# Half of the expert parts summed by TensorE instead of VectorE, and another order of loads

### What does this kernel compute?

```python
topk_w, topk_i = jax.lax.top_k(scores, 6)
...
routed = jnp.einsum('tef,efd,te->td', act, wd, combine)   # sum over the six chosen experts
shared = jax.nn.silu(h @ sg) * (h @ su) @ sd
x = x + tanh(g_ffn[0]) * (routed + shared)
x = x + tanh(g_xattn[1]) * _L1_xattn_ref(_layernorm(x), ctx, ...)
```

### What does the change do?

Odd tiles no longer go through VectorE's reduction: TensorE multiplies their six parts by the identity and accumulates them in a PSUM bank, and VectorE adds that bank to x. Two such sums stand ahead of TensorE's wait for the raw weights, each later one ahead of the two weight banks of its step. In the load queue the parts now come first; x comes in four pieces, each behind the parts of tiles 1, 5, 9 and 13, and the shared rows in pairs behind the second tile's parts. The sums use banks 2 and 3, so the norm's transposes have two banks instead of four, and the turned rank-16 factors lie in banks 5 to 7.

```diff
-        norm = norm_parts(nc, ctx, c, name, range(4), beside.ahead, added=beside.added)
+        norm = norm_parts(nc, ctx, c, name, range(2), beside.ahead, added=beside.added)
...
+    sum_bank = lambda t: c.ps[:, 2 + t // 2 % 2, 0:D]
...
     def sync(sp):
-        for ch in range(4):
-            sp.dma_start(c.X[:, 4 * ch:4 * ch + 4, :], c.x_dram[4 * ch:4 * ch + 4].rearrange("t p d -> p t d")).then_inc(x_back, 16)
-
         def load(t):
             if t >= RING:
                 sp.wait_ge(added, t - RING + 1)
             sp.dma_start(parts_in[:, t % RING, :, :].rearrange("p j d -> p (j d)"),
                          c.yt_dram[TOP * P * t:TOP * P * (t + 1), :].rearrange("(p j) d -> p (j d)", j=TOP)).then_inc(gathered[t % RING], 16)
-            sp.dma_start(shared[:, t % RING, :], c.shared_dram[t]).then_inc(gathered[t % RING], 16)
+            if t % 4 == 1:
+                ch = t // 4
+                sp.dma_start(c.X[:, 4 * ch:4 * ch + 4, :], c.x_dram[4 * ch:4 * ch + 4].rearrange("t p d -> p t d")).then_inc(shared_back[0], 16)
+            if t % 2 == 1:
+                for u in (t - 1, t):
+                    sp.dma_start(shared[:, u % RING, :], c.shared_dram[u]).then_inc(shared_back[t // 2 % 2], 16)
...
         def add(s):
-            for t in (2 * s, 2 * s + 1):
...
-                nc.vector.tensor_reduce(summed[:, t % 2, :], parts_in[:, t % RING, :, :].rearrange("p j d -> p d j"),
-                                        AX.X, ALU.add).then_inc(part_sum, 1)
...
+            t = 2 * s
+            dve.wait_ge(gathered[t % RING], 16 * (t // RING + 1))
+            if s >= 2:
+                dve.wait_ge(added, 2 * s - 3)
+            nc.vector.tensor_reduce(summed[:, s % 2, :], parts_in[:, t % RING, :, :].rearrange("p j d -> p d j"),
+                                    AX.X, ALU.add).then_inc(part_sum, 1)
+
+        def close(s):
+            t = 2 * s
+            dve.wait_ge(part_sum, s + 1)
+            dve.wait_ge(x_step, t + 2)
+            nc.vector.tensor_tensor(c.X[:, t, :], summed[:, s % 2, :], c.X[:, t, :], ALU.add).then_inc(added, 1)
+            dve.wait_ge(bank_sum, s + 1)
+            nc.vector.tensor_tensor(c.X[:, t + 1, :], sum_bank(t), c.X[:, t + 1, :], ALU.add).then_inc(added, 1)
+
+        return [(0, NT // 2, add), (0, NT // 2, close)] + [(first + 1, n, f) for first, n, f in doubled(weights.vector(dve))]
 
     def tensor(pe):
-        return doubled(weights.tensor(pe))
+        def sum_parts(s):
+            t = 2 * s + 1
+            pe.wait_ge(gathered[t % RING], 16 * (t // RING + 1))
+            if s >= 2:
+                pe.wait_ge(added, 2 * s - 2)
+            for j in range(TOP):
+                mm = nc.tensor.matmul(sum_bank(2 * s), c.ident[:, :], parts_in[:, t % RING, j, :], start=(j == 0), stop=(j == TOP - 1))
+            mm.then_inc(bank_sum, 1)
+
+        for s in range(RING // 2):
+            sum_parts(s)
+        return [(0, NT // 2 - RING // 2, lambda s: sum_parts(s + RING // 2))] + doubled(weights.tensor(pe))
```

More of the change, by code:

```diff
@@ L1344, in combine_parts @@
     summed = sb("summed_parts", [P, 2, D])
-    gathered = [sem(f"gathered{n}") for n in range(RING)]
-    x_back, x_step, part_sum, added = sem("x_back"), sem("x_step"), sem("part_sum"), sem("parts_added")
+    gathered, shared_back = [sem(f"gathered{n}") for n in range(RING)], [sem(f"rows_back{n}") for n in range(2)]
+    ct_back = sem("ct_back")
+    x_step, part_sum, bank_sum, added = sem("x_step"), sem("part_sum"), sem("bank_sum"), sem("parts_added")
+    sum_bank = lambda t: c.ps[:, 2 + t // 2 % 2, 0:D]
     parts = Core()
@@ L1367, in sync @@
             load(t)
-        sp.dma_start(c.CT[:, :, :, :].rearrange("p i k w -> p i (k w)"), c.ct_dram).then_inc(x_back, 16)
-        sp.wait_ge(x_back, 80)
+        sp.dma_start(c.CT[:, :, :, :].rearrange("p i k w -> p i (k w)"), c.ct_dram).then_inc(ct_back, 16)
+        sp.wait_ge(ct_back, 16)
     def gpsimd(pool):
         def add_shared(s):
-            if s == 0:
-                pool.wait_ge(x_back, 64)
+            pool.wait_ge(shared_back[s % 2], (32 if s % 2 else 48) * (s // 2 + 1))
             for t in (2 * s, 2 * s + 1):
-                pool.wait_ge(gathered[t % RING], 32 * (t // RING + 1))
                 nc.gpsimd.tensor_tensor(c.X[:, t, :], shared[:, t % RING, :], c.X[:, t, :], ALU.add).then_inc(x_step, 1)
@@ L1382, in add @@
         def add(s):
-            for t in (2 * s, 2 * s + 1):
-                dve.wait_ge(gathered[t % RING], 32 * (t // RING + 1))
-                if t >= 2:
-                    dve.wait_ge(added, t - 1)
-                nc.vector.tensor_reduce(summed[:, t % 2, :], parts_in[:, t % RING, :, :].rearrange("p j d -> p d j"),
-                                        AX.X, ALU.add).then_inc(part_sum, 1)
[L1389 to L1394, removed]
-    def tensor(pe):
-        return doubled(weights.tensor(pe))
+            t = 2 * s
[12 more added lines that the diff above has]
+        return [(0, NT // 2, add), (0, NT // 2, close)] + [(first + 1, n, f) for first, n, f in doubled(weights.vector(dve))]
+    def tensor(pe):
+        def sum_parts(s):
[9 more added lines that the diff above has]
+        return [(0, NT // 2 - RING // 2, lambda s: sum_parts(s + RING // 2))] + doubled(weights.tensor(pe))
     def scalar(act):
@@ L1463, in scalar @@
         act.wait_ge(lora_turned, 1)
-        nc.scalar.copy(up_at[:, :], c.ps[0:RANK, 0, 0:D]).then_inc(lora_ready, 1)
-        nc.scalar.copy(down_at[:, :], c.ps[0:RANK, 1:3, :].rearrange("p b n -> p (b n)")).then_inc(lora_ready, 1)
+        nc.scalar.copy(up_at[:, :], c.ps[0:RANK, 7, 0:D]).then_inc(lora_ready, 1)
+        nc.scalar.copy(down_at[:, :], c.ps[0:RANK, 5:7, :].rearrange("p b n -> p (b n)")).then_inc(lora_ready, 1)
         def high(n):
@@ L1491, in tensor @@
         for k in range(KT):
-            nc.tensor.transpose(c.ps[0:RANK, 0, k * P:(k + 1) * P], w.up_a[:, k, :], c.ident[:, :])
+            nc.tensor.transpose(c.ps[0:RANK, 7, k * P:(k + 1) * P], w.up_a[:, k, :], c.ident[:, :])
         for a in range(HT):
-            mm = nc.tensor.transpose(c.ps[0:RANK, 1 + a // 4, (a % 4) * P:(a % 4 + 1) * P], w.down_a[:, a, :], c.ident[:, :])
+            mm = nc.tensor.transpose(c.ps[0:RANK, 5 + a // 4, (a % 4) * P:(a % 4 + 1) * P], w.down_a[:, a, :], c.ident[:, :])
         mm.then_inc(lora_turned, 1)
@@ L1498, in fill @@
         def fill(n):
+            if n == 1:
+                pe.wait_ge(lora_ready, 2)
             if n >= 4:
@@ L1528, in fill @@
             mm.then_inc(bank_ready, 1)
-            if n == 3:
-                pe.wait_ge(lora_ready, 2)
         return [(0, BANKS, fill)]
```

### What did one profiled run look like?

One profiled execution on the slowest core, in us unless ns is written; L12 is line 12 of the kernel. 1 busy time (PEld: TensorE's weight loads), 2 busy tenths in 40 slices (PEclk: granted clock), 3 DMA queues, 4 the chain that ended last, 5 costly groups with the idle time before them and its releaser, 6 DMA issues. The chain is left out here.

```text
span 890.2 us, 16189 instructions
## 1 busy us (share of the span) xinstructions
PE 676.0 (76%) x4569; PEld 464.2 (52%) x4569; DVE 535.4 (60%) x1350; ACT 411.8 (46%) x795; POOL 347.5 (39%) x433
## 2 busy tenths in 40 slices
PE   1699999991355365999999999603958799689997
PEld 0232333330233234888888888502536578467775
DVE  4468887876784111566666666347994377763443
ACT  2589999851443232444444544302225454352222
POOL 4556563556777400456555555611220222010000
PEclk9999999855598677999999999856557999889999
DMA  5233333534878733454554554098640000000001
GB/s 190 65 96 96 125 108 119 186 119 137 240 220 250 222 94 88 128 159 141 157 157 147 152 153 129 1 336 256 242 177 1 0 1 0 0 1 24 14 9 47
DMA packets 98796, 106.69 MB, mean 120 GB/s; under 512 B 33717, under 2 KB 87050, under 8 KB 98080
## 3 DMA queue, kind: packets, MB, share of 16 engines
q1 hardware_dynamic: 85376, 77.82, 29.4%
q0 software_dynamic: 10752, 25.84, 7.9%
q10 hardware_dynamic: 2592, 2.10, 0.7%
HBM read 67.17 MB, written 47.13 MB: 128 GB/s over the span
## 5 line engine op out<-in xcount | busy, mean ns | idle before, releaser
L1190 POOL DMA_INDIRECT yt_dram<-XS,target x128 | 126.0, 984 | 148.5 <-ACT XS L1275 87.3
L444 ACT ACTIVATE probs<-ps 128x1024 f32<-128x1024 f32 x128 | 122.7, 1033 | 10.3 <-PE ps L387 10.2
L754 POOL DMA_INDIRECT xs_dram<-XS,slots x96 | 97.8, 1018 | 44.6 <-issue 28.0
L402 PE MATMUL ps<-probs,vals 128*32 128x256 f32 x1024 | 89.6, 426 | 1.9 <-DVE part L510 1.9
L651 PE MATMUL ps<-big,xh 128*128 x256 | 77.3, 302 | 6.8 <-issue 6.8
L652 PE MATMUL ps<-big,xh 128*128 x256 | 72.9, 285 | 0.0
L653 PE MATMUL ps<-big,xl 128*128 x256 | 71.1, 278 | 0.0
L1049 PE MATMUL ps<-shared_w,xt 128*128 128x384 f32 x64 | 33.1, 652 | 44.9 <-ACT xt L1083 44.9
L1284 DVE TENSOR_TENSOR xl<-ps,xh 128x512 fp32r<-128x512 f32 x64 | 44.2, 691 | 26.2 <-ACT xh L1254 24.0
L387 PE MATMUL ps<-q,k 32*128 32x256 f16 x512 | 53.5, 292 | 5.9 <-ACT probs L444 5.0
L651 PEld LDWEIGHTS ps<-big,xh 128*128 128x128 f32 x256 | 49.8, 195 | 14.8 <-issue 14.6
(11 more groups left out here) (273 smaller groups left out, 1781.1 us busy)
## 6 DMA issues: line engine op xcount, KB each, us to landing
XS<-xs_dram SPq DMA_DIRECT2D x128, 134.5 KB
parts_in<-yt_dram SPq DMA_DIRECT2D x16, 768.0 KB, 5.6
xs_dram<-xs_dram SPq DMA_DIRECT2D x32, 134.5 KB
split_dram<-split SPq DMA_DIRECT2D x16, 256.0 KB, 2.4
k<-split_dram SPq DMA_DIRECT2D x64, 64.0 KB, 2.3
q<-split_dram SPq DMA_DIRECT2D x64, 64.0 KB, 2.2
raw<-L_ffn_wg SPq DMA_DIRECT2D x32, 96.0 KB
raw<-L_ffn_wu SPq DMA_DIRECT2D x32, 96.0 KB
```

What stands on the lines that cost most here:

```text
L402: mm = nc.tensor.matmul(mix(r)[32 * j:32 * j + 32, mine // 2, :], vals[:, r4, k, mine, j, :], probs[:, w - k + j // 2, j % 2, k, :], start ...
L444: nc.scalar.activation(probs[:, w, :, :, :], scores(w % 2), ACT.Exp, scale=ALPHA).then_inc(exped, 1)
L754: nc.gpsimd.indirect_dma_start(out=c.xs_dram, out_offset=bass.IndirectOffsetOnAxis(ap=slots[:, t, j:j + 1], axis=0), in_=c.XS[:, t, :], in ...
L1190: nc.gpsimd.indirect_dma_start(out=c.yt_dram, out_offset=bass.IndirectOffsetOnAxis(ap=target[:, s // 2 % META, s % 2 * 2 + n:s % 2 * 2 + n ...
```

### How fast was the old version?

| | |
|---|---|
| time, median of 3 | 890.32 us (887.89 to 892.06) |
| profiled execution | 892.16 us, span 890.2 us |
| TensorE busy | 676.0 us (76%) |
| VectorE busy | 535.4 us (60%) |
| ScalarE busy | 411.8 us (46%) |
| GpSimd busy | 347.5 us (39%) |
| L1387, sums of six parts on VectorE, 16 of them | 43.5 us, 2755 ns each |
| first such sum starts | 590.98 us |
| last norm tile's low half (VectorE) | 672.90 us |
| first product of the next stage (TensorE) | 673.91 us |

### Faster or slower?

The edit cost 1.3% of the run time.

The changed kernel takes 903.23 us (median of 4 runs, 899.61 to 904.56) against 891.07 us for the kernel before in the same comparison: a ratio of 1.0127, 95% interval 1.0086 to 1.0169. It is slower by 12 us.

The account below looks back on a forecast made before the run. VectorE, without idle time, bounded the combination; a loop through loads and TensorE would replace it: 11 to 15 us a step instead of 8.2, three or four steps, about 10 us given back, 10 more taken: 900 us, range 880 to 916.

Parts of the forecast that it names:

- The step taken out of VectorE: VectorE in the last-layer combination: one reduction of 2.7 us less per step, 6 x 2.7 = 16 us, alone giving 874 us.
- The loop: Combination, two steps: load, parts, banks and VectorE's work in turn, 22 to 30 us, 11 to 15 a step instead of 8.2.
- The load term: Wait for parts requested after VectorE's add: the second of two tiles lands about 6 us after the first request.
- The other terms: Per two steps of the combination: 3.3 to 6.5 us of parts, 4 to 9 of banks, 9 of VectorE.
- The last sum of the prediction: Whole kernel: about 5 us more than before at full clock, 20 to 25 more at half clock; 10 taken.
- half clock, 20 to 25 us more: TensorE in the combination at half clock: the sum is 20 to 25 us more than before.
- The first steps give back about 10 us: Start of the combination: weights land some 4 us earlier and first steps have shorter reductions, giving back about 10 us.
- the order only for the later steps: TensorE does parts of tile 2k+5 ahead of banks 2k and 2k+1, which VectorE needs one step later.
- the direction: Whole kernel: slower, at chance 0.62, against 0.24 for faster and 0.14 for the same.

### Why the time rose, and where the prediction was right and wrong

**The main cause.** TensorE's list puts the sum of a tile's six parts ahead of the two weight banks of the same step. The parts are asked for only when VectorE has ended a step, so the banks wait for a load and a sum, and VectorE waits for the banks. In the changed kernel TensorE stood idle for 7.10 us up to 627.48 us, and VectorE for 5.73 us behind it. With the banks moved ahead of the sums, and nothing else, the kernel took 886.75 us instead of 903.23: 16.5 us, more than the whole loss of 12. With the order kept and only the loads of the odd tiles asked for a step earlier it took 891.36 us.

**The step taken out of VectorE was on the path, as forecast.** The prediction counted one reduction of 2.7 us less in each step (two tiles), 16 us in six. VectorE had no idle time between the steps before, and its last five steps, from 621 to 664 us, took 8.6 us each. They take 10.8 us each in the changed kernel (53.8 us from 621.27 to 675.06), and 7.4 us each when the banks go ahead of the sums and GpSimd's norm of a fourth tile comes one step later (37.2 us from 613.56 to 650.75). In the changed kernel VectorE waits 22.8 us in those five steps (5.73, 1.45, 0.28, 1.45, 4.75, 1.84, 0.64 and 6.64) and works 11.9 us less than in the same steps before (30.8 instead of 42.7), so they take 11.0 us longer (53.8 instead of 42.8).

**The loop was forecast, but its size was put too large.** The prediction said that two steps would hold 6 us of load, 3.3 to 6.5 of parts, 4 to 9 of banks and 9 of VectorE, 22 to 30 us together. Measured from the end of a step to the end of the step after next: 18.7, 20.6, 28.1 and 26.9 us. The last two also hold the wait for GpSimd; with GpSimd's norm later and nothing else changed they are 21.2 and 21.8. The load term held: parts asked for at 621.38 let the sum start at 627.48, 6.1 us. (The two rows of the kernel before from which its 6 us were read, at 630.28 and 637.04 us, give 6.8, and the second of them shows the shared rows behind the parts.) The other terms were too large. Six parts took 5.0 to 5.2 us when they started at the lower clock and 2.76 us at 2.4 GHz, where 6.5 and 3.3 were counted from a product of 16 rows that alternates with others; six of the 1.15 us named there would even be 6.9. And the banks behind them ran at the full clock: 1.12 + 1.16 us instead of 2.07 + 2.08.

**The last sum of the prediction doesn't follow from its terms.** A step of 11 to 15 us instead of 8.2, in three or four steps, less 10 us given back, is -2 to 1 us at the full clock and 10 to 17 at half; it wrote 5 and 20 to 25, and took 10. Measured were 2.2 us a step in five steps, with nothing given back.

**The case "half clock, 20 to 25 us more" didn't come.** The granted clock between 622 and 640 us was 0.81, against 0.50 before and 0.50 from 617 to 640 us in a kernel with the new order of loads and all sums on VectorE. So the sums on TensorE raised it for the banks between them. It was not full throughout: the three sums that started after a wait for parts took 5.02, 5.19 and 4.37 us, 6.3 more in all than three of 2.76.

**"The first steps give back about 10 us" was wrong.** The weights did land 4.5 us earlier (605.14 instead of 609.62 us). But the very first banks already stood behind a sum: VectorE waited 7.22 us for them, and ended step 2 at 621.7 us, as before (621.6). All that had been gained before that was gone. With the banks ahead of the sums step 2 ended 6.6 us sooner after the stage's first request (35.5 instead of 42.1 us), so the same order ate this gain too. The prediction had seen the order only for the later steps. With the new order of loads alone, and all sums on VectorE, the kernel took 889.19 us, no difference from 890.32 that the runs can tell.

**A second loop was missed.** GpSimd norms every fourth tile, and this norm, which waits for TensorE's transposes, stands in its list ahead of the shared rows of the next steps. The transposes had become late: GpSimd stood 24.00 us ahead of that norm, and VectorE waited 6.64 us for the add of shared rows that had long been loaded. With this norm one step later alone the stage was 5.2 us shorter in the trace, but the time, 899.80 us, isn't clear of the changed kernel's 903.23. With the banks already ahead of the sums, moving this norm took the median from 886.75 to 882.12 us, and a wait of 6.94 us was gone. In the kernel before, GpSimd waited 12.51 us at the same place and VectorE not at all, since VectorE still had its longer steps to do. The Trainium skill, page "TensorE: Matmul & The Clock Gate", section "Architectural detail: the array is 16× 32×32, not 1× 128×128", says that ScalarE and VectorE work strictly first in, first out, and GpSimd likewise within each of its cores. The trace agrees: the shared rows, asked for at 641.36 us, need about 7 us to land (an estimate from 641.52 to 648.44 in the run with the norm later), and their add then stood some 17 us, until 665.79, behind the norm.

So the direction was right, and the main mechanism was the one named. That the 900 forecast lay so near the 903 measured is partly luck: terms of the loop that were too large, and a last sum above its own terms, stood against a gain that never came and a loop on GpSimd that wasn't seen.

### What carries over to other kernels?

Before moving work to an engine that seems to have room, write down its list in order and ask of each new item what it waits for and what stands behind it. An item that waits for a load belongs behind everything that another engine needs sooner: here that one line was worth 16.5 us. When a step of the limiting engine gets shorter, look for orders on the other engines that were harmless only because that engine was always last.

### What did the runs show of the hardware?

TensorE can look full in the profile and stay at its lower clock. In the kernel before it was busy 16.84 us of 18 at a granted clock of 0.50 and then 16.00 of 16, in banks in which products of 16 rows alternate with ones of 128:

```profile
640.00:656.00 16.00, 16.00 (x48) 10.41 (x46) 15.97 (x20) 5.17 (x11) 4.26 (x5) 0.50 0.77 307
```

With sums of 128 x 128 by 256 columns between the same banks, it was at 0.81 while busy only 12.52 us of 18, and 0.94 over 601 to 640 us in the kernel with the banks first. A bank of the same kind took 2.28 us instead of 4.15. The clock was raised in the course of a sum: one that started after an idle time took 5.0 to 5.2 us, the one behind it 2.76. It fell in two ways. In the kernel before, a bank took 4.15 us after 4.66 us without work. In the changed kernel it fell with no idle time at all: the last sum ends at 658.2 us, banks follow it without a pause, and near 662.6 us their rows grow longer:

```profile
661.99 0.69 PE L1543 MATMUL ps<-down_b,down_at 16*128 16x256 f32 x2
662.62 0.95 PE L1545 MATMUL ps<-ident,down 128*128 128x128 f32 x4
663.36 1.06 PE L586 MATMUL ps<-ident,xattn_xn 128*128 128x128 f32 x4
664.35 1.22 PE L1543 MATMUL ps<-down_b,down_at 16*128 16x256 f32 x2
```

The Trainium skill, page "TensorE: Matmul & The Clock Gate", section "What's actually happening", says that the clock is set by how busy the engine has recently been. The sums agree with that. The stretches that the profile calls busy and in which the clock stayed at 1.2 GHz or fell to it differ from it if busy is read off the profile's rows, and there the measurement decides. Which feature of the 16-row banks keeps the clock down wasn't tried.
